# A quarter of the pixel re-sorting moved from GpSimd to VectorE in a one-core vision tower

## The chip, the cores and the metric

The kernel runs on one core of one Trainium2 chip. The metric is the device time of one execution in microseconds. Short names used below, as in the profile: PE is TensorE, DVE is VectorE, ACT is ScalarE, POOL is GpSimd, SP is SyncE (here it only issues DMAs).

## What is computed

64 images of 224 x 224 pixels are cut into patches of 64 x 25 pixels that overlap sideways (steps of 64 down and 12 across, 51 patches an image), embedded into 64 channels, and sent through one attention block and one block of six experts with two chosen per token:

```python
p = _unfold(x, PH, PW, SH, SW)               # 64 x 25 patches, strides 64 and 12
h = gelu(einsum('bnk,kd->bnd', p, weight) + bias)
h = h + attention(layernorm(h))              # dots, dots squared, QR-based term, 1x1 conv, softmax
h = h + top2_experts(layernorm(h))
```

The change concerns only how the pixels reach the first of these lines.

## The kernel before

Two images share the 128 partitions of most tiles (a pair; 32 pairs), and the work is done in 4 groups of 8 pairs. The embedding is done in 8 steps (`STEPS`), two per group; a step covers 4 pairs.

**Pixels.** For each step `e` and each half of the batch, `strips_in` (L201 to L210) issues three DMAs that bring the strips of 64 pixel rows into `pixels0`, a ring of four raw buffers (`RAWS`); half 0 is issued by SP, half 1 by ACT. From step 4 on the issue waits until the raw buffer of four steps ago has been re-sorted (`even`, `odd` of that half).

**Re-sorting.** `to_phases` (L212 to L219) copies 64 partitions x 1368 elements from the raw buffer into `pixels1` so that even and odd columns land in different partition halves and columns of one phase lie side by side. A step takes four such copies: two halves of the batch times two parities. DVE does both parities of half 0 (`shift`, L591), ACT does half 1 even (`shift`, L341), POOL does half 1 odd (L253 and L254). From step 3 on a copy waits for the embedding three steps before (`ROWS`).

**Embedding.** `embed(e)` on PE (L1024 on) waits for all four copies of the step and does 26 matmuls of 204 columns (52 records in the trace). Two steps fill a group, then ACT applies the GELU, PE centres (L1048), DVE copies the centred values (L600), ACT squares them, PE averages (L1055), ACT takes the square root (L338), DVE takes the reciprocal (L606) and scales (L610).

**Order.** Nothing is scheduled by a tool: each engine's program is written out by hand in its block, and it runs in that order; semaphores tie them. DVE's order is shift(0) to shift(3), centre of group 0, shift(4), normalise group 0, centre of group 1, shift(5), five small preparations (L756 to L760), normalise group 1, shift(6), shift(7), centre of group 2, and so on. ACT's order is strips of steps 0 to 3, shift(0), strips 4, shift(1), strips 5, shift(2), strips 6, GELU 0, shift(3), strips 7, squares 0, shift(4), GELU 1, square root 0, and so on. PE does embeddings 0 to 5 with the centring and averaging in between, then the transposes of the first groups (tokens), and embeddings 6 and 7 only after those.

POOL clears tiles first (`vbd` at L243 and L251, some small ones), then does its eight copies, then waits for them (L255) and clears the key tile `kbd` (L256, 128 x 6528). After all copies of all engines it clears the scratch areas that reuse the raw buffers (L262, L263); later it fills the keys and masks the queries.

Of the kernel before, what the change touches and what calls it, by code (L numbers as in the profile page):

```python
# [29 lines left out]
STEPS = 2 * GROUPS  # L30
# [40 lines left out]
def vit_tower_kernel(nc, x, wpack, out):  # L71
# [7 lines left out]
    with ExitStack() as ctx:  # L79
# [40 lines left out]
        def raw(e, half):  # L120
            return pixels_sb[0][64 * half:64 * half + 64, (e % RAWS) * XG:(e % RAWS + 1) * XG]

        def phases(e, half):
            a = (2 * (e % ROWS) + half) * RG
            return pixels_sb[1][:, a:a + RG].rearrange("p (u a j) -> p u a j", u=PHASES, a=STRIPS)
# [86 lines left out]
        def to_phases(eng, copy, e, half, par):  # L212

            eng.wait_ge(S[f"pix{half}_{e}"], 16 * NH)
            eng.wait_ge(S["raw_pads"], 1)
            if e >= ROWS:
                eng.wait_ge(S["embed"], e - ROWS + 1)
            src = raw(e, half).rearrange("p (a j u t) -> p t u a j", a=STRIPS, j=PER, u=PHASES)[:, par]
            copy(phases(e, half)[64 * par:64 * par + 64], src).then_inc(S[("even", "odd")[par] + str(half)], 1)  # L219
# [21 lines left out]
        def _(pool):  # L241
# [8 lines left out]
                pool.wait_ge(S["zero_vbd"], 1 + half)  # L250
                pool.memset(vbd[64 * half:64 * half + N, :, :, half, D:D + 1], 1.0).then_inc(S["zero_vbd"], 1)  # L251
            pool.wait_ge(S["zero_vbd"], 3)
            for e in range(STEPS):  # L253
                to_phases(pool, pool.tensor_copy, e, 1, 1)  # L254
            pool.wait_ge(S["odd1"], STEPS)  # L255
            pool.memset(KBD[:, :], 0.0).then_inc(S["zero_kbd"], 1)  # L256

            for half in range(2):
# [323 lines left out]
        def _(dve):  # L582
# [8 lines left out]
            def shift(e):  # L591
                to_phases(dve, nc.vector.tensor_copy, e, 0, 0)
                to_phases(dve, nc.vector.tensor_copy, e, 0, 1)

            def center(g, first_bank, tag=""):
                dve.wait_ge(S[f"cen{tag}_mm"], g + 1)
                if g >= 2:
                    dve.wait_ge(S[f"xn{tag}_done"], g - 1)
                    dve.wait_ge(S[f"sq{tag}_done"], g - 1)
                nc.vector.tensor_copy(slot(xc, g), bank[first_bank + g % 2][:, 0:GN]).then_inc(S[f"xc{tag}_done"], 1)  # L600
# [141 lines left out]


            shift(0)
            shift(1)
            shift(2)
            shift(3)
            center(0, 2)
# [784 lines left out]
```

## Time and profile before

| | us |
|---|---|
| median of 3 runs | 390.53 |
| lowest and highest run | 388.94, 393.9 |
| the profiled execution, whole time | 392.77 |
| its span (first to last instruction) | 390.9 |
| granted PE clock, mean over the span | 0.924 |
| PE busy | 346.9 |
| DVE busy | 253.4 |
| ACT busy | 185.0 |
| POOL busy | 77.9 |

A row of a timeline gives the start in the span, the duration (of several alike instructions together, where it ends with x2 or more), the engine, the line, and what is written from what. In brackets stands how long the engine had been idle and what ended that. ACTq and SPq are the queues that issue DMAs. DVE and POOL rows are single instructions or runs without a pause.

### The profile page before, as it was taken

The numbers are of one execution on the slowest core, as the hardware profiler recorded it, in microseconds if no ns is written. First come the engines' busy times: TensorE is split into PE (matmuls) and PEld (weight loads), VectorE is DVE, ScalarE is ACT, GpSimd is POOL, SyncE is SP. The second block draws the span as 40 slices with busy tenths as digits, with TensorE's granted clock in tenths as the row PEclk, the third lists the DMA queues.
The fourth block names the chain that finished last, engine by engine and source line by source line (L and its number), as shares of the span: only waits on it lengthen the run. The fifth ranks groups of instructions, "written<-read, shape, count | busy, mean of one in ns | idle before, by whom it ended". The sixth has DMA issues, their size and how long they took to land.

```text
span 390.9 us, 7590 instructions
## 1 busy us (share of the span) xinstructions
PE 346.9 (89%) x2822; PEld 231.6 (59%) x2822; DVE 253.4 (65%) x559; ACT 185.0 (47%) x377; POOL 77.9 (20%) x72
## 2 busy tenths in 40 slices
PE   4499876787698999999999999999998998998994
PEld 2386554684567666676787766775775544444421
DVE  0986896987967998988644454884787126664430
ACT  0547585606335446442464434845543326686501
POOL 7835665000040211411111111110100000000000
PEclk9799998999559999999999999999999559999956
DMA  8999300000000000000000000000000000011002
GB/s 217 349 329 292 90 1 2 3 3 2 0 2 3 3 2 3 0 1 2 2 2 0 0 2 1 2 2 0 3 0 3 0 0 0 2 21 22 0 3 43
DMA packets 16689, 13.74 MB, mean 35 GB/s; under 512 B 4112, under 2 KB 16400, under 8 KB 16528
## 3 DMA queue, kind: packets, MB, share of 16 engines
q1 hardware_dynamic: 10128, 7.93, 7.4%
q10 hardware_dynamic: 6528, 5.36, 4.9%
q8 instruction: 22, 0.36, 0.4%
q14 instruction: 11, 0.09, 0.1%
HBM read 12.45 MB, written 0.84 MB: 34 GB/s over the span
## 4 chain that ended last, share of the span: by engine, by line
PE 61%; DVE 20%; ACT 7%; issue 6%; ACTq 3%; DMA 1%; POOL 1%; DVEq 0%
PE bank L1247 14%; PE bank L1236 10%; PE bank L1266 6%; PE bank L1354 5%; ACT pixels L342 3%; PE bank L1380 3%; DVE rstd L606 3%; ACTq L210 3%; PE bank L1256 3%; PE bank L1040 2%; DVE pixels L219 2%; PE bank L1346 2%; PE bank L1370 2%; PE bank L1275 2%; DMA pixels<-in_x_dram 1%
## 5 line engine op out<-in xcount | busy, mean ns | idle before, releaser
L1247 PE MATMUL bank<-pixels,convw 104*104 104x408 f32 x192 | 71.4, 507 | 1.5 <-DVE pixels L822 1.4
L293 POOL TENSOR_TENSOR qbd<-q,weights 128x416 f32<-128x416 f32 x32 | 29.4, 919 | 137.2 <-PE bank L1236 137.1
L1236 PE MATMUL bank<-kbd,qbd 128*104 128x204 f32 (+1 forms) x256 | 50.5, 341 | 1.1 <-ACT kbd L382 0.7
L1040 PE MATMUL bank<-pixels,weights 128*64 128x204 f32 x416 | 39.5, 351 | 7.9 <-ACT pixels L342 5.7
L1236 PEld LDWEIGHTS bank<-kbd,qbd 128*104 128x104 f32 x256 | 42.3, 174 | 5.4 <-issue 3.6
L1247 PEld LDWEIGHTS bank<-pixels,convw 104*104 104x104 f32 x192 | 30.1, 170 | 24.5 <-issue 24.4
L455 ACT ACTIVATE normed<-bank,weights 128x51 f32<-128x51 f32 (+1 forms) x32 | 9.7, 303 | 73.1 <-PE bank L1275 73.1
L1040 PEld LDWEIGHTS bank<-pixels,weights 128*64 128x64 f32 x416 | 34.6, 143 | 13.9 <-issue 10.8
L219 DVE COPY pixels<-pixels 64x1368 f32<-64x1368 f32 x16 | 34.8, 2172 | 11.8 <-DMA pixels<-in_x_dram 11.4
L1266 PEld LDWEIGHTS bank<-vbd,pixels 115*52 115x52 f32 x512 | 28.3, 130 | 22.1 <-issue 16.4
L931 DVE TENSOR_TENSOR pixels<-pixels,bank 128x408 f32<-128x408 f32 x24 | 13.6, 576 | 34.6 <-PE bank L1370 23.2
L1266 PE MATMUL bank<-vbd,pixels 115*52 115x18 f32 (+1 forms) x512 | 31.4, 204 | 3.3 <-DVE pixels L809 3.3
L818 DVE TENSOR_REDUCE pixels<-bank 104x8 f32<-104x408 f32 x32 | 18.6, 580 | 23.2 <-PE bank L1247 22.3
L443 ACT ACTIVATE pixels<-bank 104x408 f32<-104x408 f32 x64 | 32.7, 510 | 0.0
L809 DVE COPY pixels<-bank 115x416 f32<-115x416 f32 x32 | 18.8, 587 | 18.8 <-PE bank L1256 17.2
L219 POOL COPY pixels<-pixels 64x1368 f32<-64x1368 f32 x8 | 24.2, 3029 | 16.7 <-DMA pixels<-in_x_dram 11.9
L606 DVE RECIPROCAL rstd<-rstd 128x408 f32<-128x408 f32 (+1 forms) x10 | 21.9, 2188 | 6.8 <-ACT rstd L338 6.6
L1354 PE MATMUL bank<-pixels,weights 128*128 128x408 f32 x48 | 24.4, 594 | 2.0 <-ACT pixels L507 2.0
L450 ACT ACTIVATE probs<-pixels 104x408 f32<-104x408 f32 x32 | 17.3, 541 | 16.1 <-DVE pixels L822 12.8
L442 ACT ACTIVATE pixels<-bank 104x204 f32<-104x204 f32 x64 | 21.4, 334 | 4.6 <-PE bank L1236 4.4
L342 ACT ACTIVATE pixels<-pixels 64x1368 f32<-64x1368 f32 x8 | 21.1, 2635 | 5.1 <-issue 4.9
L822 DVE SCALAR_TENSOR_TENSOR pixels<-bank,mixc,pixels 104x408 f32<-104x408 f32 x32 | 20.6, 643 | 1.1
(161 smaller groups left out, 541.0 us busy)
## 6 DMA issues: line engine op xcount, KB each, us to landing
pixels<-in_x_dram ACTq DMA_DIRECT2D x24, 218.0 KB, 9.8
pixels<-in_x_dram SPq DMA_DIRECT2D x24, 218.0 KB, 11.0
weights<-in_w_dram SPq DMA_DIRECT2D x1, 1260.0 KB, 14.2
out_dram<-pixels SPq DMA_DIRECT2D x8, 102.0 KB
weights<-in_w_dram SPq DMA_DIRECT2D x1, 432.0 KB, 4.2
```

Of the source, the lines that this page charges most:

```text
L219: copy(phases(e, half)[64 * par:64 * par + 64], src).then_inc(S[("even", "odd")[par] + str(half)], 1)
L293: pool.tensor_tensor(qbd[u][:, :].rearrange("p (c h i) -> p c h i", c=NC4, h=H), qv.unsqueeze(2).to_broadcast([128, NC4, H, NI]), w("headm ...
L342: return nc.scalar.activation(dst, src, ACT.Copy)
L442: nc.scalar.activation(e, src[:, :, 0, :], ACT.Copy).then_inc(S["sq3"], 1)
L443: nc.scalar.activation(r, bank[b][0:HI, 0:8 * N], ACT.Square).then_inc(S["sq3"], 1)
L606: nc.vector.reciprocal(r, r).then_inc(S[f"rcp{tag}_done"], len(parts))
L822: nc.vector.scalar_tensor_tensor(tb[u][0:HI, :].rearrange("p (a n) -> p a n", n=N), a, cvec, rmaxc[u][0:HI, :].unsqueeze(2).to_broadcast([ ...
L1040: last = nc.tensor.matmul(bank[g % 2][64 * half:64 * half + 64, (e % 2) * SN:(e % 2 + 1) * SN], w("tok")[:, v * C:(v + 1) * C], src, start ...
L1236: last = nc.tensor.matmul(bank[b][0:HI, c * 4 * N:(c + 1) * 4 * N], qbd[u][:, ch * HI:(ch + 1) * HI], KBD[:, ds(s * 4 * N, 4 * N)], start= ...
L1247: last = nc.tensor.matmul(bank[2][0:HI, 0:8 * N], convw[0:HI, k * HI:(k + 1) * HI], src, start=(k == 0), stop=(k == 2))
L1266: last = nc.tensor.matmul(bank[4][0:NC4 * NI, h * V9:(h + 1) * V9], pts[u][0:64 + N, h * NC4 * NI:(h + 1) * NC4 * NI], VBD[0:64 + N, ds(s ...
L1354: nc.tensor.matmul(bank[2 + m % 2][:, 0:GN], w("w2")[:, (j - 1) * 128:j * 128], h1[m % 2], start=True, stop=True).then_inc(S["l2"], 1)
```

## The change

POOL's eight copies and its wait for them are taken out, and DVE's `shift` gets a third copy, of half 1 odd. ACT keeps its copy of each step.

```diff
--- before.py
+++ after.py
@@ -250,9 +250,6 @@
                 pool.wait_ge(S["zero_vbd"], 1 + half)
                 pool.memset(vbd[64 * half:64 * half + N, :, :, half, D:D + 1], 1.0).then_inc(S["zero_vbd"], 1)
             pool.wait_ge(S["zero_vbd"], 3)
-            for e in range(STEPS):
-                to_phases(pool, pool.tensor_copy, e, 1, 1)
-            pool.wait_ge(S["odd1"], STEPS)
             pool.memset(KBD[:, :], 0.0).then_inc(S["zero_kbd"], 1)
 
             for half in range(2):
@@ -591,6 +588,7 @@
             def shift(e):
                 to_phases(dve, nc.vector.tensor_copy, e, 0, 0)
                 to_phases(dve, nc.vector.tensor_copy, e, 0, 1)
+                to_phases(dve, nc.vector.tensor_copy, e, 1, 1)
 
             def center(g, first_bank, tag=""):
                 dve.wait_ge(S[f"cen{tag}_mm"], g + 1)
```

The lines behind the removed ones carry numbers three lower in the changed kernel up to `shift`, and two lower after it.

POOL's program at the start, before; `pix1_e` is the arrival of half 1 of step e, `odd1` counts the copies of half 1 odd:

```order
L251 MEMSET vbd 51x256 [waits zero_vbd]
L219 COPY pixels<-pixels 64x1368 [waits raw_pads,pix1_0,zero_vbd]
L219 COPY pixels<-pixels 64x1368 [waits raw_pads,pix1_1]
L219 COPY pixels<-pixels 64x1368 [waits raw_pads,pix1_2]
L219 COPY pixels<-pixels 64x1368 [waits embed,raw_pads,pix1_3]
L219 COPY pixels<-pixels 64x1368 [waits embed,raw_pads,pix1_4]
L219 COPY pixels<-pixels 64x1368 [waits embed,raw_pads,pix1_5]
L219 COPY pixels<-pixels 64x1368 [waits embed,raw_pads,pix1_6]
L219 COPY pixels<-pixels 64x1368 [waits embed,raw_pads,pix1_7]
L256 MEMSET kbd 128x6528 [waits odd1]
L262 MEMSET pixels 128x512 [waits even1,odd1,odd0,even0]
```

The same place of POOL's program in the changed kernel:

```order
L251 MEMSET vbd 51x256 [waits zero_vbd,pads]
L251 MEMSET vbd 51x256 [waits zero_vbd]
L253 MEMSET kbd 128x6528 [waits zero_vbd]
L259 MEMSET pixels 128x512 [waits even1,odd1,odd0,even0]
L260 MEMSET pixels 128x2048
```

The clearing of `kbd` now waits only for POOL's own earlier clearings, and POOL's next instruction is the clearing of scratch that waits for all copies.

DVE's program before, from the copies of step 4 on (L600 copies a centred group, L606 and L610 normalise one):

```order
L219 COPY pixels<-pixels 64x1368 [waits embed,raw_pads,pix0_4] x2
L606 RECIPROCAL rstd<-rstd 128x408 [waits std_done]
L610 TENSOR_TENSOR normed<-centered,rstd 128x408 [waits rcp_done]
L600 COPY centered<-bank 128x408 [waits cen_mm]
L219 COPY pixels<-pixels 64x1368 [waits embed,raw_pads,pix0_5] x2
L756 RECIPROCAL mixc<-mixc 104x3 [waits w_rest,sqv]
```

The same place of DVE's program in the changed kernel:

```order
L219 COPY pixels<-pixels 64x1368 [waits embed,raw_pads,pix0_4] x2
L219 COPY pixels<-pixels 64x1368 [waits embed,raw_pads,pix1_4]
L604 RECIPROCAL rstd<-rstd 128x408 [waits std_done]
L608 TENSOR_TENSOR normed<-centered,rstd 128x408 [waits rcp_done]
L598 COPY centered<-bank 128x408 [waits cen_mm]
L219 COPY pixels<-pixels 64x1368 [waits embed,raw_pads,pix0_5] x2
L219 COPY pixels<-pixels 64x1368 [waits embed,raw_pads,pix1_5]
L754 RECIPROCAL mixc<-mixc 104x3 [waits w_rest,sqv]
```

Each step has a third copy, which waits for the pixels of the other half and stands ahead of whatever follows the step on DVE.

## Rows read from the trace of the kernel before

**Rows 1.** The page: busy time of each engine, and the chain that ended last.

```profile
PE 346.9 (89%) x2822; PEld 231.6 (59%) x2822; DVE 253.4 (65%) x559; ACT 185.0 (47%) x377; POOL 77.9 (20%) x72
...
PE 61%; DVE 20%; ACT 7%; issue 6%; ACTq 3%; DMA 1%; POOL 1%; DVEq 0%
```

**Rows 2.** Instructions of line 219 (ns min/median/max), and DVE's group in the page.

```profile
L219 DVE COPY pixels<-pixels x16: 1332/1395/3728, 10.1 to 59.2; 64x1368 f32<-64x1368 f32 x16
L219 POOL COPY pixels<-pixels x8: 2559/2842/3766, 9.4 to 44.8; 64x1368 f32<-64x1368 f32 x8
...
L219 DVE COPY pixels<-pixels 64x1368 f32<-64x1368 f32 x16 | 34.8, 2172 | 11.8 <-DMA pixels<-in_x_dram 11.4
```

**Rows 3.** Timeline of DVE, early copies (start us, us, engine, line, what).

```profile
10.10 3.02 DVE L219 COPY pixels<-pixels 64x1368 f32<-64x1368 f32 x1 [10.10 <-DMA pixels<-in_x_dram]
...
18.22 3.73 DVE L219 COPY pixels<-pixels 64x1368 f32<-64x1368 f32 x1
...
26.13 3.82 DVE L219 COPY pixels<-pixels 64x1368 f32<-64x1368 f32 x2 [1.32 <-DMA pixels<-in_x_dram]
```

**Rows 4.** Timeline of POOL up to 56 us.

```profile
1.17 3.94 POOL L243 MEMSET vbd<- 128x4608 f32 x1
...
6.43 1.20 POOL L251 MEMSET vbd<- 51x256 f32 x2
9.36 2.56 POOL L219 COPY pixels<-pixels 64x1368 f32<-64x1368 f32 x1 [1.73 <-issue]
...
17.30 3.39 POOL L219 COPY pixels<-pixels 64x1368 f32<-64x1368 f32 x1 [0.35 <-DMA pixels<-in_x_dram]
...
44.78 3.77 POOL L219 COPY pixels<-pixels 64x1368 f32<-64x1368 f32 x1 [3.06 <-PE bank L1040]
48.60 6.64 POOL L256 MEMSET kbd<- 128x6528 f32 x1
```

**Rows 5.** Timeline of DVE from 40.98 to 61 us.

```profile
40.98 2.70 DVE L606 RECIPROCAL rstd<-rstd 128x408 f32<-128x408 f32 x1 [2.81 <-ACT rstd L338]
...
44.71 5.05 DVE L219 COPY pixels<-pixels 64x1368 f32<-64x1368 f32 x2
...
54.08 6.42 DVE L219 COPY pixels<-pixels 64x1368 f32<-64x1368 f32 x4
60.52 0.58 DVE L600 COPY centered<-bank 128x408 f32<-128x408 f32 x1
...
54.08 2.27 DVE L219 COPY pixels<-pixels 64x1368 f32<-64x1368 f32 x1
```

**Rows 6.** Timeline of PE up to 62 us.

```profile
4.98 5.63 PE L1179 MATMUL bank<-weights 128*128 128x408 f32 x8 [4.98 <-DMA weights<-in_w_dram]
15.49 16.14 PE L1040 MATMUL bank<-pixels,weights 128*64 128x204 f32 x156 [4.89 <-ACT pixels L342]
...
33.36 4.71 PE L1040 MATMUL bank<-pixels,weights 128*64 128x204 f32 x52 [0.84 <-ACT pixels L342]
...
61.74 1.73 PE L1055 MATMUL bank<-square,weights 128*128 128x408 f32 x2 [4.16 <-ACT square L332]
```

**Rows 7.** Timeline of ACT and its DMA queue up to 41 us.

```profile
12.66 2.58 ACT L342 ACTIVATE pixels<-pixels 64x1368 f32<-64x1368 f32 x1
15.27 2.72 ACTq L210 DMA_DIRECT2D pixels<-in_x_dram  x3
...
20.77 1.94 ACTq L210 DMA_DIRECT2D pixels<-in_x_dram  x3
...
25.50 3.03 ACTq L210 DMA_DIRECT2D pixels<-in_x_dram  x3
...
40.28 0.60 ACT L338 ACTIVATE rstd<-bank,weights 128x408 f32<-128x408 f32 x1
```

**Rows 8.** Stretches: start:end, length, busy time (instructions) of each engine, PEclk, DMA.

```profile
16.00:17.00 1.00, 1.00 (x10) 0.78 (x8) 1.00 (x1) 0.00 (x0) 0.95 (x1) 0.50 1.13 355
...
22.00:23.00 1.00, 1.00 (x15) 0.88 (x12) 1.00 (x1) 0.19 (x1) 0.00 (x0) 1.00 1.11 325
...
300.00:320.00 20.00, 17.66 (x67) 10.08 (x65) 6.25 (x14) 6.17 (x13) 0.00 (x0) 0.60 0.00 0
```

## Prediction

> **What bounds the kernel now.** I read the page's busy shares first, then the chain that ended last, then, because the change touches only the first sixth of the span, the timelines of the engines up to 62 us, engine by engine. PE is busy for 346.9 us of a 390.9 us span, and the chain lies mostly on it, with a fifth on DVE [rows 1]. That average says nothing about the stage that is changed. The re-sorting is 24 copies at the start: 16 on VectorE (DVE), 8 on GpSimd (POOL), and 8 more on ScalarE (ACT).
>
> The first thing to see is that a copy on DVE takes either about 1.37 us or two to three times that: the shortest is 1332 ns, the longest 3728 ns, while POOL's shortest is 2559 ns [rows 2]. The long ones are those that meet something on POOL. The copy at 18.22 lasts 3.73 us, to 21.95, and POOL's copy of 17.30 ends at 20.69, that is 1.26 us before it: the DVE copy sat still until POOL was through. The very first DVE copy lasts 3.02 us, from 10.10 to 13.12; POOL's copy of 9.36 ended at 11.92. POOL waits for DVE too: its copy of 44.78 lasts 3.77 us instead of 2.6 [rows 3, 4]. The clearing of the key tile by POOL does the same: it runs from 48.60 to 55.24, and the DVE copy that starts at 54.08 needs 2.27 us, so it ends 1.11 us after the clearing [rows 4, 5]. These are turns at something the two share, one whole instruction at a time. With 1.37 us for a free copy, 16 copies would be 21.9 us; they are 34.8 [rows 2], so 12.9 us of DVE's busy time is standing still.
>
> The second thing is who sets the pace. There are two stretches.
> - Up to about 41 us, two chains run side by side. PE starts the first embedding at 15.49, released by ACT's copy, and does three without a gap in 16.14 us; at 33.36 it waits 0.84 us for ACT before the fourth, which takes 4.71 us [rows 6]. ACT goes from copy to DMA issues to copy with hardly a pause; its square root at 40.28 releases DVE's reciprocal at 40.98 [rows 5, 7].
> - From 40.98 to 60.52 DVE has no idle time at all: reciprocal, two copies (step 5), reciprocal, four copies (steps 6 and 7), and then the copy of the third centred group. PE sits for 4.16 us, until 61.74, for what follows from that copy [rows 5, 6]. In this stretch every microsecond on DVE is one of the kernel, and all of PE's later work stands behind it in order.
>
> **The change, part by part.**
> *Eight POOL copies go.* The first ended at 11.92 and the last piece of its step at 15.24, so its own length was on nobody's path. What goes with them is the standing still on DVE.
>
> *POOL's clearing of the key tile comes forward.* It waited for the eighth POOL copy; now nothing stands ahead of it but the small clearings, which end at 6.43 + 1.20 = 7.63 [rows 4]. Its length when free: the same kind of instruction takes 3.94 us for 4608 columns, or 0.855 ns a column, so 6528 columns are 5.58 us. (The 6.64 us of its row include 1.15 us in which the DVE copy of step 5 was still running, to 49.75, which leaves 5.49.) It runs from about 7.7 to 13.2. The first DVE copy, ready at 10.10, therefore waits for it and ends 1.2 us later, at 14.4 instead of 13.12. After that POOL has nothing to do until the last re-sorting copy, so all other 23 copies are free.
> The Trainium skill (SBUF — State Buffer, section "Who interferes with whom") says that the port pair is held for the whole instruction by whoever issued first, and that the other blocks fully. The trace agrees: the three pairs above end 1.1 to 1.3 us after POOL. Taken by itself this rule speaks against one piece of the change, since the clearing is the one POOL instruction left and it is issued first. If it did not block, the first copy would end at 11.5 and the start would be gained rather than lost.
>
> *Eight copies come to DVE, as the third of each step.* A free copy with its gap is (6.42 - 2.27) / 3 = 1.38 us [rows 5].
> Start: the third copy of step 0 ends at 14.4 + 2 x 1.38 = 17.2. Until now the last piece of step 0 was ACT's, at 12.66 + 2.58 = 15.24 [rows 7]. So the first embedding starts at about 17.4 instead of 15.49: +1.95 us. Step 1's third copy ends at 17.2 + 4.1 = 21.3 and step 2's at 25.5, both before PE, shifted, can ask for them (it does three embeddings in 16.14 us, the second from about 24 us). Step 3 waits for its pixels, as now at 26.13 [rows 3], and ends at 30.3.
> What of the 1.95 us reaches 40.98? On PE: the wait of 0.84 us before the fourth embedding takes up that much [rows 6], which leaves 1.1. On ACT: the issue of the strips of step 4 now waits for the third DVE copy, since that copy frees the raw buffer; behind it in ACT's queue stand its next re-sorting copy, the GELU and the square root. That is +1.95 too, from 15.27. But of the four sets of three DMA issues two are long: 2.72 and 3.03 us, where the set at 20.77 takes 1.94 [rows 7]. I read the surplus, 0.78 and 1.09, as waiting for room in the queue, which ends at a fixed time whenever the issue begins; both together are 1.87 and take up the shift. If they do, 1.1 us from PE is what arrives; if they don't, 1.95. The trace doesn't settle it. I take 1.1, as the surplus is on single issues while their neighbours are equal.
> Second stretch: step 5 costs 3 x 1.38 = 4.1 instead of 5.05, because the collision with POOL's copy of 44.78 is gone: -0.9. Steps 6 and 7 cost 6 x 1.38 = 8.3 instead of 6.42, of which 0.9 was the collision with the clearing: +1.85 [rows 5]. Together +0.9 (rounded).
>
> *Bounds.* The clearing and the copy are priced by rows of the same shapes. What no row shows is three DVE copies in a row while POOL rests and DMA writes; DVE's free copies between 13 and 30 us lay under full DMA traffic and took the short time, so the lower end is 1.35 us, and the upper end the mean of all DVE copies, 34.8 / 16 = 2.17 [rows 2]. With the upper end the second stretch costs (9 x 2.17) - 11.47 = +8.1 us instead of +0.9. I take 1.38, since all long copies have a POOL partner.
>
> **Sum.** +1.1 + 0.9 = +2.0 us at the copy of 60.52, and behind it everything keeps its order. Against the profiled execution's own 392.77 us (span 390.9, 1.87 around it) that is 394.8. The runs shown have a median of 390.53, 2.2 below it, and lie 5 us apart; so for the median I write 392.5. About 2% (7.8 us) is what a measurement of this kernel can tell from no change, and 2.0 is far inside it.
>
> **The rivals.**
> - *The released port wins.* DVE's sum falls: 12.9 us of standing still go and 8 x 1.38 = 11.0 come, -1.9 us. If the pace of the whole prologue went by DVE's total, the kernel would end at 388.6. For it: DVE is the fullest engine of the second stretch. Against it: most of the standing still (2.4 us at 18.22, the 1.65 of the first copy) lies before 41 us, where DVE has slack, and only 2.3 + 0.9 us of it lie in the stretch that DVE rules, in which three of the added copies lie as well. The Trainium skill (GPSIMD Engine Reference, section "Key points") calls VectorE about twice as fast at elementwise work; the trace agrees, 1.37 against 2.56 us, but a queue decides, not the rate.
> - *ACT's queue carries the whole lateness.* Nothing is absorbed: 1.95 + 0.9 = +2.9, so 393.4. For it: ACT has hardly an idle moment from 12.66 to 40.9. Against it: the two long issues.
> - *Slower.* The clock. PE idles from 10.6, and the granted clock is 0.50 when the first embedding starts; at that level ten matmuls fit in a microsecond, at 1.00 fifteen [rows 8]. The idle time ahead of that embedding and ahead of 61.74 becomes longer by 2.0 and by about 1 us. Should this put PE into one more stretch at half clock like that of 300 to 320 (0.60 on the mean), a fully busy PE would lose half of up to 18 us, +9, plus the 2.0: 401.5, 2.8% slower. It takes 12 us of such a stretch to pass the 2%. Against it: after both gaps the lower clock is there already, and it rises again once PE has worked.
>
> **How the numbers follow.** Forecast 0.62 (own range 391.3 to 393.2), released port 0.15, ACT's queue 0.16, clock 0.05, something else 0.02. The time is that of the first. The range takes in the two small rivals and the scatter of the runs, 388.3 to 396.0; outside it lie the clock and the ends of the scatter, under 2 in 10. Faster by over 2% would need a gain of 7.8 us, four times the whole saving on DVE: 0.02. Slower by over 2%: the clock and a share of dear copies, 0.05. The rest, 0.93, is within 2%.
>
> **What would show it.** All re-sorting copies on DVE but the first near 1.37 us, and the first one near 4.3; the clearing from about 7.7 to 13.2; the first embedding near 17.4 instead of 15.49; ACT's square root at 41.4 instead of 40.28 (at 42.2 the ACT rival is right); DVE from that reciprocal to the third centred copy 20.4 instead of 19.5 us; that copy near 62.5. If it stands at 60.5 or earlier, the released port has won. A wrong prediction would come from long DVE copies without a POOL partner, from a first embedding that doesn't move, or from a different count of half-clock stretches after 62 us.

## The result and the profile after

The changed kernel is slower by a little: ratio to the kernel before 1.0072, 95% interval 1.0054 to 1.0091, or 2.8 us (2.1 to 3.5). This ratio is one of fast runs alone, those within 1.5% of the fastest run of the same kernel (24 of the 42 before and 38 of the 42 after). Over all 42 runs of each the medians are 391.9 and 389.8 us, 2.1 us apart. Either way it is inside the 2% that the forecast called "within". The forecast had summed +2.0 us and written 392.5 us, with a range from 391.3 to 393.2; the median of 391.9 lies in it, although the base that the forecast started from, 390.53 from three runs, was 0.7 above the median of 42. Measured again in two later sessions against the kernel before, the changed kernel gave 1.0108 (1.0042 to 1.0174) and 1.0114 (1.0052 to 1.0177).

The two profiled executions say the opposite: 390.78 us after against 392.77 before. The one of before was among the longer runs of its kernel. They can be compared mark by mark, not by their ends.

The page of the changed kernel, busy time, and DVE's re-sorting group, which answer to [rows 1, 2]:

```profile
PE 339.6 (87%) x2822; PEld 229.2 (59%) x2822; DVE 255.0 (66%) x567; ACT 185.0 (48%) x377; POOL 52.6 (14%) x64
...
L219 DVE COPY pixels<-pixels 64x1368 f32<-64x1368 f32 x24 | 35.7, 1486 | 11.8 <-DMA pixels<-in_x_dram 11.1
```

Eight copies more cost DVE 0.9 us in sum (35.7 against 34.8), and its mean copy fell from 2172 to 1486 ns. POOL lost 25.3 us of work. So the cost of the added copies, 11 us, was nearly all paid by the standing still that went.

The timeline of DVE after (start us, us, engine, line, what), for [rows 3, 5]:

```profile
10.26 4.04 DVE L219 COPY pixels<-pixels 64x1368 f32<-64x1368 f32 x1 [10.26 <-DMA pixels<-in_x_dram]
14.34 1.34 DVE L219 COPY pixels<-pixels 64x1368 f32<-64x1368 f32 x1
...
41.75 2.70 DVE L604 RECIPROCAL rstd<-rstd 128x408 f32<-128x408 f32 x1 [2.41 <-ACT rstd L335]
...
45.48 4.16 DVE L219 COPY pixels<-pixels 64x1368 f32<-64x1368 f32 x3
...
53.97 8.29 DVE L219 COPY pixels<-pixels 64x1368 f32<-64x1368 f32 x6
62.29 0.58 DVE L598 COPY centered<-bank 128x408 f32<-128x408 f32 x1
```

The timeline of POOL after, for [rows 4]:

```profile
7.68 5.54 POOL L253 MEMSET kbd<- 128x6528 f32 x1
62.40 0.99 POOL L259 MEMSET pixels<- 128x512 f32 x2 [49.18 <-DVE pixels L219]
```

The clearing ends at 13.22, and the first DVE copy, ready at 10.26, ends at 14.30. No later copy is long. From the first reciprocal to the third centred copy DVE now takes 62.29 - 41.75 = 20.54 us; it was 19.54.

ACT and its queue after, for [rows 7]:

```profile
17.15 2.13 ACTq L210 DMA_DIRECT2D pixels<-in_x_dram  x3
...
22.06 1.95 ACTq L210 DMA_DIRECT2D pixels<-in_x_dram  x3
...
26.84 2.09 ACTq L210 DMA_DIRECT2D pixels<-in_x_dram  x3
...
41.05 0.60 ACT L335 ACTIVATE rstd<-bank,weights 128x408 f32<-128x408 f32 x1
```

The first set of issues starts 1.88 us later, the third 1.34 later, and the square root only 0.77 later than at 40.28: the two surpluses of before (2.72 and 3.03 for three issues) have shrunk to 2.13 and 2.09.

PE after, for [rows 6]:

```profile
17.21 16.36 PE L1038 MATMUL bank<-pixels,weights 128*64 128x204 f32 x156 [7.18 <-DVE pixels L219]
...
34.39 4.71 PE L1038 MATMUL bank<-pixels,weights 128*64 128x204 f32 x52
...
63.50 1.73 PE L1053 MATMUL bank<-square,weights 128*128 128x408 f32 x2 [5.88 <-ACT square L329]
...
74.38 1.13 PE L1093 MATMUL bank<-pixels 128*64 128x64 f32 x16 [1.76 <-DVE pixels L620]
...
85.01 9.19 PE L1038 MATMUL bank<-pixels,weights 128*64 128x204 f32 x104
```

The first embedding is released by DVE and starts 1.72 us later. The averaging of the third group is 1.76 us later (63.50 against 61.74). But embeddings 6 and 7, which before were the second of these rows,

```profile
72.47 0.69 PE L1095 MATMUL bank<-pixels 128*64 128x64 f32 x16 [1.76 <-DVE pixels L622]
...
80.37 9.19 PE L1040 MATMUL bank<-pixels,weights 128*64 128x204 f32 x104
```

are 4.64 us later. In between nothing was changed. The first of these rows, the matmuls behind PE's next wait, is only 1.91 us later (74.38 against 72.47), so most of the extra time lies behind it. The stretches of both kernels (length, then busy time and count of PE, its weight loads, DVE, ACT, POOL, then PE's granted clock) show what differs; first before, then after:

```profile
62.00:66.00 4.00, 4.00 (x38) 2.51 (x40) 1.74 (x2) 2.18 (x6) 3.66 (x6) 0.64 0.02 4
66.00:72.00 6.00, 4.29 (x80) 3.24 (x76) 4.35 (x5) 5.52 (x14) 0.58 (x2) 1.00 0.00 0
72.00:78.00 6.00, 5.53 (x137) 4.75 (x140) 5.42 (x12) 3.14 (x9) 0.00 (x0) 1.00 0.02 4
```

```profile
62.00:66.00 4.00, 2.50 (x6) 1.33 (x6) 3.44 (x5) 1.52 (x3) 3.43 (x5) 0.50 0.00 0
66.00:72.00 6.00, 5.62 (x97) 4.57 (x96) 2.48 (x3) 5.50 (x13) 2.20 (x5) 0.91 0.01 3
72.00:78.00 6.00, 4.24 (x56) 3.36 (x55) 4.71 (x8) 2.70 (x9) 0.00 (x0) 0.66 0.01 3
```

After a wait of 5.88 instead of 4.16 us, PE was granted 0.50 from 62 to 66 us, and then fell once more between 72 and 78 us, where before it stayed at 1.00. At the end of the kernel it was the other way round, which is why the traced ends mislead: from 370 to 380 us before was granted 0.61 and after 1.00 (0.57 and 0.56 in two later traces of the changed kernel, so this differs from run to run).

```profile
370.00:380.00 10.00, 9.70 (x25) 3.02 (x25) 4.28 (x8) 0.30 (x1) 0.00 (x0) 0.61 0.01 2
```

```profile
370.00:380.00 10.00, 9.70 (x33) 3.75 (x32) 4.92 (x10) 2.57 (x5) 0.00 (x0) 1.00 0.01 2
```

### The profile page after: what moved, and what is told of

Same layout as the page of the kernel before. It is cut to its first block, busy times and chain, and to the rows that moved or that the text cites. A ratio compares the mean times of both kernels' runs of the same rounds, so it can differ in the third digit from the quotient of the medians.

```text
span 389.0 us, 7590 instructions
## 1 busy us (share of the span) xinstructions
PE 339.6 (87%) x2822; PEld 229.2 (59%) x2822; DVE 255.0 (66%) x567; ACT 185.0 (48%) x377; POOL 52.6 (14%) x64
## 4 chain that ended last, share of the span: by engine, by line
PE 66%; DVE 21%; issue 6%; ACT 3%; DMA 2%; SPq 0%; DVEq 0%; ACTq 0%
PE bank L1245 14%; PE bank L1234 10%; PE bank L1038 8%; PE bank L1264 6%; PE bank L1352 5%; DVE pixels L219 3%; DVE rstd L604 3%; PE bank L1254 3%; PE bank L1344 2%; DMA pixels<-in_x_dram 2%; PE bank L1368 2%; PE bank L1378 2%; PE bank L1273 2%; PE bank L1075 2%; PE bank L1046 1%
## 5 line engine op out<-in xcount | busy, mean ns | idle before, releaser
L219 DVE COPY pixels<-pixels 64x1368 f32<-64x1368 f32 x24 | 35.7, 1486 | 11.8 <-DMA pixels<-in_x_dram 11.1
L511 ACT ACTIVATE pixels<-bank,weights 128x408 f32<-128x408 f32 x24 | 14.4, 599 | 10.9 <-PE bank L1352 10.3
```

## The experiments

Two things were to be tested: whether the early clearing and the nine copies of steps 5 to 7 are the two terms of the sum, and whether PE's clock is a third. "The averaging" below is PE's averaging of the third group.

### The changed kernel once more

No edit.

> The changed kernel once more, for a second trace. In its first trace PE's fourth averaging (the variance of the third group) starts 1.76 us later than before, but embedding 6 starts 4.6 us later, with a second stretch at half clock from 73 to 82 us in between; the whole kernel is 2.1 to 3.5 us slower over many runs. Turns-at-the-port theory: the third centred copy again at 62.3 us, within 0.3. Clock theory (what goes beyond 1.8 us comes from where the half-clock stretches fall, which differs from run to run): the start of embedding 6 and of the attention loop moves by some us between two traces of the same kernel while the copy at 62.3 stays. If instead embedding 6 is again at 85 us, the extra half-clock stretch belongs to this kernel. Ratio to before 1.005 to 1.009.

The timeline, DVE's third centred copy and then PE:

```profile
62.80 0.58 DVE L598 COPY centered<-bank 128x408 f32<-128x408 f32 x1
...
64.01 1.73 PE L1053 MATMUL bank<-square,weights 128*128 128x408 f32 x2 [5.87 <-ACT square L329]
...
84.10 9.19 PE L1038 MATMUL bank<-pixels,weights 128*64 128x204 f32 x104
```

The centred copy came 0.51 later than in the first trace, not within 0.3, since ACT's square root stood at 41.56 (one set of DMA issues took 2.84 us again). From the averaging to embedding 6 it took 20.09 us, against 21.51 in the first trace and 18.63 before. So that stretch varies by 1.4 us between two runs of one kernel, and both times it is longer than before. The ratio, 1.0108, lies above the expected 1.005 to 1.009, though its interval reaches down to 1.0042.

### The clearing cut in two

(from the changed kernel)

```diff
-            pool.memset(KBD[:, :], 0.0).then_inc(S["zero_kbd"], 1)
+            pool.memset(KBD[:, 0:2900], 0.0).then_inc(S["zero_kbd"], 1)
+            pool.wait_ge(S["odd1"], 4)
+            pool.memset(KBD[:, 2900:], 0.0).then_inc(S["zero_kbd"], 1)
...
-                pool.wait_ge(S["zero_kbd"], 1)
+                pool.wait_ge(S["zero_kbd"], 2)
```

> The changed kernel with the clearing of the key tile cut in two: 2900 columns ahead of the first pixels, the rest after VectorE's copies of step 3, where VectorE waits anyway. Turns-at-the-port theory: the first copy takes 1.4 us instead of 4.0, the third of step 0 ends at 14.4, ScalarE's copy releases the first embedding at 15.5 again, ScalarE's square root is back at 40.3, the third centred copy at 61.4 (0.9 later than before the change, 0.9 earlier than in the changed kernel). Whole time 0.9 to 1.9 us above before: ratio 1.002 to 1.005. Rival (three copies one behind another on VectorE make the start late, not the clearing): first embedding stays at 17.2 and the third centred copy at 62.3, ratio 1.007.

The timeline, three rows of DVE and then PE's first embeddings:

```profile
10.06 1.36 DVE L219 COPY pixels<-pixels 64x1368 f32<-64x1368 f32 x1 [10.06 <-DMA pixels<-in_x_dram]
...
32.48 2.27 DVE L219 COPY pixels<-pixels 64x1368 f32<-64x1368 f32 x1
...
61.61 0.58 DVE L600 COPY centered<-bank 128x408 f32<-128x408 f32 x1
...
15.79 15.15 PE L1040 MATMUL bank<-pixels,weights 128*64 128x204 f32 x156 [6.21 <-DVE pixels L219]
```

The first copy takes 1.36 instead of 4.04 us, and with that the first embedding is back to 15.79 (released by DVE, not by ACT's copy at 15.5 as expected) and the square root to 40.38. Three copies in a row do not by themselves make the start late; the clearing did. The second part of the clearing, moved to 30.5 us, met the copy of 32.48 (2.27 us), where DVE has slack. The centred copy stands at 61.61, as expected. The ratio is 1.0026 with an interval from 0.9967 to 1.0084: of the right size, but not told apart from no change or from the changed kernel.

### Only the late third copies moved

```diff
-            for e in range(STEPS):
+            for e in range(5):
                 to_phases(pool, pool.tensor_copy, e, 1, 1)
-            pool.wait_ge(S["odd1"], STEPS)
+            pool.wait_ge(S["odd1"], 5)
...
                 to_phases(dve, nc.vector.tensor_copy, e, 0, 1)
+                if e >= 5:
+                    dve.wait_ge(S["odd1"], e)
+                    to_phases(dve, nc.vector.tensor_copy, e, 1, 1)
```

(from the kernel before)

> The kernel before, with only the third copies of steps 5, 6 and 7 moved to VectorE; GpSimd keeps those of steps 0 to 4 and clears the key tile after them (about 32.5 to 38 us). Turns-at-the-port theory: nothing changes up to ScalarE's square root at 40.3; then the stretch up to the third centred copy lasts 20.4 instead of 19.5 us, so that copy is at 61.4, the same as with the split clearing although the first part of the kernel is quite different. Ratio 1.002 to 1.005. Rival (VectorE's total decides): VectorE stands still more than in the changed kernel, so the ratio would be above 1.007.

The timeline of DVE, and two rows of PE:

```profile
33.13 6.07 DVE L219 COPY pixels<-pixels 64x1368 f32<-64x1368 f32 x1
...
40.61 2.70 DVE L609 RECIPROCAL rstd<-rstd 128x408 f32<-128x408 f32 x1
...
61.16 0.58 DVE L603 COPY centered<-bank 128x408 f32<-128x408 f32 x1
...
62.37 1.73 PE L1058 MATMUL bank<-square,weights 128*128 128x408 f32 x2 [5.87 <-ACT square L332]
...
81.56 9.19 PE L1043 MATMUL bank<-pixels,weights 128*64 128x204 f32 x104
```

The stretch from the reciprocal to the centred copy is 61.16 - 40.61 = 20.55 us, the same as in the changed kernel (20.54) from a different first part. That is the second term by itself: 1.0 us. "Nothing changes up to the square root" was a miss: ACT's three sets of issues took 1.97, 2.39 and 2.17 us, the square root came at 39.20, and DVE was held instead by the clearing, which ran from 32.57 to 38.11 and stretched one copy to 6.07 us. The ratio, 1.0014 (0.9958 to 1.0069), is slightly below the expected band. VectorE stood still more here than in the changed kernel, and the kernel was not slower for it.

### The early clearing done twice

```diff
             pool.memset(KBD[:, :], 0.0).then_inc(S["zero_kbd"], 1)
+            pool.wait_ge(S["zero_kbd"], 1)
+            pool.memset(KBD[:, :], 0.0).then_inc(S["zero_kbd"], 1)
...
-                pool.wait_ge(S["zero_kbd"], 1)
+                pool.wait_ge(S["zero_kbd"], 2)
```

(from the changed kernel)

> The changed kernel with the early clearing of the key tile done twice, so that GpSimd holds what it shares with VectorE for 5.5 us more at the start. Turns-at-the-port theory: VectorE's third copy of step 0 and the first embedding move from 17.2 to about 22.7 us, ScalarE's square root from 41.1 to 46 to 47, the third centred copy from 62.3 to 67 to 68; no copy later on is long. Ratio to before 1.018 to 1.024. Rival (the start is set by the arrival of pixels and has slack left): the third centred copy moves by under 3 us, ratio under 1.014.

The timeline, the two clearings on POOL and then DVE:

```profile
7.69 5.54 POOL L253 MEMSET kbd<- 128x6528 f32 x1
13.29 6.51 POOL L255 MEMSET kbd<- 128x6528 f32 x1
...
10.29 4.03 DVE L219 COPY pixels<-pixels 64x1368 f32<-64x1368 f32 x1 [10.29 <-DMA pixels<-in_x_dram]
14.35 6.52 DVE L219 COPY pixels<-pixels 64x1368 f32<-64x1368 f32 x1
20.90 1.36 DVE L219 COPY pixels<-pixels 64x1368 f32<-64x1368 f32 x1
...
67.52 0.58 DVE L600 COPY centered<-bank 128x408 f32<-128x408 f32 x1
```

The two engines take turns whole instruction by whole instruction: the second clearing waits for the first copy (6.51 instead of 5.54 us), then the second copy waits for it (6.52). The first embedding starts at 22.40, ACT's square root at 46.27, the centred copy at 67.52, 5.2 us later than in the changed kernel, for 5.5 us of holding. The ratio is 1.0213 (1.0154 to 1.0272). So the start has no slack left beyond what the changed kernel had used up.

### POOL's copies put where DVE makes none

```diff
+            pool.memset(KBD[:, 0:2900], 0.0).then_inc(S["zero_kbd"], 1)
+            pool.wait_ge(S["odd1"], 4)
+            pool.memset(KBD[:, 2900:], 0.0).then_inc(S["zero_kbd"], 1)
+            pool.wait_ge(S["zero_kbd"], 2)
+            for e in range(5, STEPS):
+                pool.wait_ge(S["odd1"], e)
+                if e == STEPS - 1:
+                    pool.wait_ge(S["prep"], 5)
+                to_phases(pool, pool.tensor_copy, e, 1, 1)
...
-                to_phases(dve, nc.vector.tensor_copy, e, 1, 1)
+                if e < 5:
+                    to_phases(dve, nc.vector.tensor_copy, e, 1, 1)
```

(from the changed kernel, whose one clearing this replaces)

> Meant to beat both: VectorE does the third copy of steps 0 to 4, where it has slack; GpSimd clears in two parts and does the third copies of steps 5, 6 and 7 at times when VectorE makes none (5 and 6 after VectorE's copies of step 4, 7 during the second reciprocal). Turns-at-the-port theory: no copy of VectorE after 41 us takes over 1.45 us, the stretch from the first reciprocal to the third centred copy shrinks from 19.5 to about 16.5 us, that copy is at 57.5 and the kernel 3.0 us faster than before: ratio 0.990 to 0.994. Rival (something else sets this stretch, such as ScalarE's chain or PE): the third centred copy stays above 59 and the ratio is 0.996 or more. If the reciprocal also took turns with GpSimd, its row would show over 4 us instead of 2.7.

The copies of line 219 (ns min/median/max), then DVE and POOL around the second reciprocal:

```profile
L219 DVE COPY pixels<-pixels x21: 1334/1374/1520, 10.0 to 56.3; 64x1368 f32<-64x1368 f32 x21
L219 POOL COPY pixels<-pixels x3: 2598/2617/2629, 37.8 to 48.7; 64x1368 f32<-64x1368 f32 x3
```

```profile
48.85 2.70 DVE L613 RECIPROCAL rstd<-rstd 128x408 f32<-128x408 f32 x1 [0.30 <-ACT rstd L343]
...
57.66 0.58 DVE L607 COPY centered<-bank 128x408 f32<-128x408 f32 x1
...
48.67 2.63 POOL L219 COPY pixels<-pixels 64x1368 f32<-64x1368 f32 x1 [5.57 <-DVE mixc L767]
```

No copy is stretched on either engine (the longest on DVE takes 1520 ns); POOL's copy of step 7 runs beside the reciprocal, and neither is longer for it. The stretch is 57.66 - 41.05 = 16.61 us and the centred copy is 2.86 us earlier than before. The ratio is 0.9895 (0.9832 to 0.9959), just below the expected 0.990. Run again in a later session:

> The version with GpSimd's copies in VectorE's gaps, once more beside the others: ratio to before 0.988 to 0.993, third centred copy at 57.6 us.

It gave 0.9927 (0.9896 to 0.9958), with the centred copy at 57.69. This version beats both kernels; in the later session it was 2.8 us faster than before (389.5 x 0.0073), and the changed kernel of the same session 4.4 us slower (389.5 x 0.0114).

### PE kept busy in its wait

Extra matmuls ahead of the averaging, seven in the changed kernel, five in the kernel before, three in the version with gaps:

```diff
             q_and_k(1)
+            pe.wait_ge(S["std_done"], 2)
+            for _ in range(7):
+                nc.tensor.matmul(bank[5][:, 0:GN], w("tok")[:, 0:128], w("tok")[:, 0:GN], start=True, stop=True)
             variance(2, 4)
```

> The changed kernel with seven extra matmuls of 408 columns into a free bank ahead of the averaging of the third group, in the 5.9 us in which PE waits for it. They write nothing that is read. Theory of the clock as second cost (the longer wait of PE lets the granted clock fall earlier, and PE then works longer at the lower level, up to about 67 us, and sometimes once more from 73 to 82): PE's granted clock stays at 1.00 from 56 to 72 us, the averaging takes 0.95 instead of 1.73 us, and from the averaging to embedding 6 it takes 18 to 18.6 us instead of 21.5 (20.1 in the second trace of the same kernel). Ratio to before 1.001 to 1.006, lower than the changed kernel's 1.007 in the same comparison. Rival (only the 1.8 us on VectorE count, the rest is scatter): the same ratio as the changed kernel, 1.006 to 1.009.

PE's rows and stretches in the changed kernel with the extra matmuls:

```profile
64.01 0.95 PE L1053 MATMUL bank<-square,weights 128*128 128x408 f32 x2 [1.20 <-ACT square L329]
...
81.45 9.19 PE L1038 MATMUL bank<-pixels,weights 128*64 128x204 f32 x104
```

```profile
62.00:66.00 4.00, 2.80 (x20) 1.51 (x19) 3.87 (x5) 2.00 (x4) 2.92 (x4) 1.00 0.00 0
66.00:72.00 6.00, 5.12 (x96) 3.89 (x93) 3.44 (x4) 5.80 (x15) 2.72 (x6) 1.00 0.00 0
72.00:78.00 6.00, 4.49 (x94) 3.77 (x96) 5.73 (x12) 3.21 (x10) 0.00 (x0) 1.00 0.01 3
```

The granted clock stays at 1.00, the averaging takes 0.95 instead of 1.73 us, and from there to embedding 6 it takes 17.44 us, against 21.51 and 20.09 without the extra matmuls. The ratio is 1.0029 (0.9999 to 1.0059). Since the plain kernel had been timed in another session, the two were put beside each other:

> The changed kernel beside the filled one on the same chip, since the two were compared with the kernel before in different sessions. Both theories: ratio to before 1.005 to 1.010. Clock theory: from the averaging of the third group to embedding 6 it takes 20 to 21.5 us, as in its two earlier traces, with a granted clock under 0.7 from 62 to 66 us.

> The changed kernel with the seven extra matmuls in PE's wait, beside the plain one. Clock theory: from the averaging to embedding 6 17.4 us again, and a ratio to before that is 0.002 to 0.007 below that of the plain changed kernel of the same session. Rival (the lower clock there costs nothing in the end): both ratios within 0.001 of each other.

The plain changed kernel gave 1.0114 (1.0052 to 1.0177), the filled one 1.0046 (1.0001 to 1.0090); the difference is of the expected size, 0.007, or 2.7 us, though the intervals overlap. From the averaging to embedding 6 they took 20.15 us (63.65 to 83.80) and 18.68 us (64.26 to 82.94); in the filled run the clock stayed at 1.00 from 60 to 72 us but was 0.72 from 72 to 78. So "17.4 us again" was a miss: filling one wait doesn't rule out the next fall.

The counterpart on the kernel before:

> The kernel before with five such extra matmuls in its wait of 4.2 us ahead of the same averaging, as the counterpart of the filled changed kernel. Clock theory: the lower clock from 61.7 to 64.9 us goes, the averaging takes 0.95 us, and the kernel gains at most 1 us (ratio 0.996 to 1.000), less than the filled changed kernel gains over the changed one. Rival (a lower clock here is never on the path): ratio 1.000 with all marks where they were.

The averaging took 0.85 us there, and to embedding 6 it was 17.28 us (62.01 to 79.29) against 18.63. The whole-kernel ratio is 0.9960 (0.9904 to 1.0016): by the middle value it gained 1.6 us, at the edge of what was expected, and it can't be told from nothing (over all its 12 runs the median is 390.38 us, against 389.41 for the kernel before in that session). In that trace an earlier low stretch lengthened embedding 5 to 6.39 us, which no edit explains; it shows how these stretches come and go.

> The version with GpSimd's copies in VectorE's gaps, with three extra matmuls in PE's wait of 2.2 us ahead of the averaging. The clock theory expects little here, since the granted clock was 1.00 at that place already: ratio to before 0.988 to 0.992, the same as without the extra matmuls within the error; the third centred copy at 57.6 us as before them.

0.9917 (0.9878 to 0.9956), with the centred copy at 57.52: no gain over the same version without extra matmuls, as expected. PE's wait there was 2.19 us in the first trace of that version, with the clock at 1.00 already; in the second trace the clock did fall behind it, to 0.56 from 60 to 62 us.

The traces of all versions, side by side, tell the low stretch behind the wait from the second one. The first part runs from the averaging to PE's first matmuls behind its next wait of over 1 us (line 1095 of the kernel before), the second part from there to embedding 6; all in us. Two numbers in a cell are two runs of one kernel, three are three.

| | PE's wait | first part | second part | clock falls again in the second part |
|---|---|---|---|---|
| before | 4.16 | 10.73 | 7.90 | no |
| changed | 5.88, 5.87, 5.88 | 10.88, 10.92, 10.95 | 10.63, 9.17, 9.20 | yes, in all three |
| clearing cut in two | 5.87 | 10.99 | 9.26 | yes |
| clearing done twice | 5.89 | 10.88 | 10.64 | yes |
| only the late copies moved | 5.87 | 11.27 | 7.92 | no |
| copies in gaps | 2.19, 2.20 | 9.49, 10.07 | 9.38, 9.36 | yes, in both |
| before, wait filled | filled | 9.39 | 7.89 | no |
| changed, wait filled | filled | 9.50, 9.49 | 7.94, 9.19 | no, yes |
| gaps, wait filled | filled | 9.50 | 9.36 | yes |

Filling the wait shortens the first part by 1.34 us in the kernel before and by 1.4 us in the changed one. So the low clock behind this wait costs both kernels about the same; the longer wait of the changed kernel added 0.15 to 0.22 us there. What sets the changed kernel apart is the second part, longer by 1.27 to 2.73 us, and it goes with the second fall of the clock. That fall doesn't follow the wait: it is missing behind a wait of 5.87 us with only the late copies moved, and present behind one of 2.2 us with the copies in gaps, filled or not. PE's waits just ahead of it are nearly the same in the kernel before (0.42 and 1.76 us) and in the changed one (0.39 and 1.76). It shows in nine of the ten traces of kernels that clear the key tile, or its first part, at the start, and in none of the three that clear it only later; whether that is cause or chance isn't shown.

## Why the prediction was right, and where its sum fell short

- *The clearing comes forward and holds the first copy.* Right: 7.68 to 13.22, copy end 14.30 (14.4 forecast). The split clearing undid exactly this, and the doubled one enlarged it.
- *The first embedding at 17.4.* It was 17.21. Released by DVE, as forecast.
- *What reaches the square root: +1.1, not 1.95.* Measured 0.77 in the first trace, and 1.28 and 0.93 in the two others (41.56 and 41.21 against 40.28). PE's wait of 0.84 us ahead of the fourth embedding had gone, in the first trace. The reading of ACT's long issues as a wait that ends at a fixed time held in the first trace (2.13 and 2.09 where 2.72 and 3.03 had been), and only partly in the second (2.84 for the third set). What frees them wasn't tested. The rival by which ACT's queue carries the whole lateness is out for the square root.
- *Second stretch: +0.9.* Measured +1.00 (20.54 against 19.54), of which copies of step 5 4.16 (4.1 forecast) and of steps 6 and 7 8.29 (8.3). The kernel with only the late copies moved shows it alone, 20.55. The 23 copies without a partner took (35.7 - 4.04) / 23 = 1.38 us on the mean, so the upper bound of 2.17 is out.
- *The sum at the third centred copy: 62.5.* Measured 62.29, 62.80 and 62.44.
- *The released port.* It didn't win, as forecast: DVE's sum rose by 0.9 us rather than falling by 1.9: 12.9 us of standing still went and 11.0 us of copies came, but the clearing put 2.7 us of waiting on the first copy. Above all, three added copies lie where DVE sets the pace. The version with POOL's copies in DVE's gaps showed that the port's release could be won by placing them.
- *"Behind it everything keeps its order", and so +2.0 for the whole kernel.* This step was too small for the stretch behind the averaging. The order was kept, but not the duration: from the averaging to embedding 6 the changed kernel took 21.51, 20.09 and 20.15 us in three traces against 18.63 in the one trace before, so embedding 6 comes 3.4 to 4.6 us later. The prediction named the clock as a rival, put its price at 9 us for a long stretch only, and set against it that the lower clock was there already after both waits. That held for the low stretch behind the averaging, which took 0.15 to 0.22 us more. The growth of the wait itself was mis-sized, 1.72 us instead of about 1: what step 5 gave back made up for the late start (the centring matmuls ahead of the wait begin at 55.30 against 55.26), and the whole 1.87 us of steps 6 and 7 fell on the wait. The term left out is the second fall, 1.3 to 2.7 us in the traces; a different count of half-clock stretches after 62 us was named as a sign of a wrong prediction. What brings it stays open.
- *The whole time.* That it came out close to the sum is in part luck. Against +2.0 stand 2.8 us by the ratio and 2.1 by the medians of all runs, both less than the 3.4 to 4.6 us at embedding 6, since low stretches elsewhere fall differently: from embedding 6 to the end the changed kernel took 304.0, 307.1 and 307.2 us in its three traces, against 310.5 in the trace of before, one of its longer runs. How that divides stays open: there is only one trace a run.

## What to carry to other kernels

Before moving work between VectorE and GpSimd, look at the long instances of an otherwise constant instruction: what stood still there is given back, and what GpSimd does next takes the place of what was removed. Count the moved work by the stretch in which the receiving engine sets the pace; the same copies are free ahead of a wait and cost their full length behind it, and a GpSimd copy can be put in a pause of VectorE, or beside an instruction that doesn't take turns with it, such as the reciprocal here. Where the change lengthens a wait of TensorE, look at the granted clock behind it in several traces of both kernels, and at how far the low stretch reaches: here the one right behind the wait cost about the same after 4.2 as after 5.9 us, and a later one came and went between runs of one kernel.

## What the runs showed of the hardware that was not expected

The turns are strict in both directions and alternate when both engines have work waiting: in the kernel with two clearings they went clearing, copy, clearing, copy (5.54, 4.03, 6.51, 6.52 us), each stretched by what was left of the other. This agrees with what the Trainium skill (SBUF — State Buffer, section "Who interferes with whom") states of the shared port pair, that it is held for a whole instruction.

The fp32 reciprocal took 2.70 us beside a GpSimd copy of 2.63 us, and 2.70 without one; both kept their length. The same section says that a VectorE instruction with at most one SBUF input, outside the two-port modes, doesn't contend with GpSimd. The two lengths are what that rule would give; in which mode the reciprocal ran, no run here shows.

Behind a wait of 5.9 us PE was granted 0.54 and 0.58 from 64 to 68 us in the second and third trace of the changed kernel, and in all three of its traces the clock fell a second time between 72 and 78 us (means of 0.66, 0.72 and 0.72), where the trace of before has 1.00. A wait of that length doesn't always bring the second fall: with only the late copies moved PE waited 5.87 us and was granted 1.00 from 72 to 78.
